# A two-layer graph network on one core: one eight-row edge gather per tile, another order of Tensor's products, and shorter stages outside the two loops

**Profile.** One profiled execution on the slowest core, in us unless ns is written; L12 is line 12 of the kernel. 1 busy time (PEld: TensorE's weight loads), 2 busy tenths in 40 slices (PEclk: granted clock), 3 DMA queues, 4 the chain that ended last, 5 costly groups with the idle time before them and its releaser, 6 DMA issues. The chain is left out here.

```text
span 5660.9 us, 72026 instructions
## 1 busy us (share of the span) xinstructions
PE 3957.0 (70%) x16615; PEld 1879.4 (33%) x16615; DVE 4836.4 (85%) x8216; ACT 3071.6 (54%) x7974; POOL 4181.1 (74%) x3896
## 2 busy tenths in 40 slices
PE   1077887787878888757777777777777777777760
PEld 1044444444444444432223323232232223222320
DVE  6278777787777877769999999999999999999986
ACT  1022222222222222217888888888888888888863
POOL 6577777777777777727777777777777777777735
PEclk7599999999999999989999999999999999999995
DMA  4133333333333333302222222222222222222224
GB/s 142 36 77 76 77 77 77 77 76 76 77 77 77 76 77 77 76 19 71 76 77 80 78 77 76 82 77 76 77 82 76 77 77 81 76 77 76 82 69 109
DMA packets 362738, 435.56 MB, mean 77 GB/s; under 512 B 180947, under 2 KB 268270, under 8 KB 362327
## 3 DMA queue, kind: packets, MB, share of 16 engines
q0 software_dynamic: 140032, 187.51, 15.3%
q1 hardware_dynamic: 222551, 246.69, 13.7%
HBM read 214.05 MB, written 219.80 MB: 77 GB/s over the span
## 5 line engine op out<-in xcount | busy, mean ns | idle before, releaser
L1062 POOL DMA_INDIRECT xg<-x1tab,edge x1712 | 1826.7, 1067 | 521.7 <-issue 517.1
L680 POOL DMA_INDIRECT bg<-btab,mt x1568 | 1688.3, 1077 | 479.3 <-issue 474.5
L813 PE MATMUL pagg<-ohh,stt 128*128 128x512 bf16 x4704 | 1699.6, 401 | 467.5 <-DVE ohh L733 467.5
L1153 PE MATMUL ps<-work,ident 128*128 128x512 f32 x3424 | 1668.0, 610 | 370.1 <-DVE work L1249 250.5
L814 PE MATMUL pagg<-ohh,stt 128*128 128x270 bf16 x4704 | 1370.1, 291 | 0.0
L1206 DVE TENSOR_TENSOR work<-pw,xg 128x1024 f32<-128x1024 f32 x856 | 911.1, 1084 | 80.6 <-DMA xg<-x1tab,edge 24.8
L1153 PEld LDWEIGHTS ps<-work,ident 128*128 128x128 f32 x3424 | 623.3, 192 | 980.0 <-issue 800.2
L776 ACT CAST joined<-rest 128x256 bf16<-128x256 f32 x196 | 79.7, 407 | 1578.8 <-DVE rest L703 1578.8
L813 PEld LDWEIGHTS pagg<-ohh,stt 128*128 128x128 bf16 x4704 | 481.2, 102 | 1146.9 <-DVE ohh L733 543.8
L1147 PE MATMUL pw<-w,et 99*128 99x512 bf16 x1712 | 527.5, 392 | 462.9 <-DVE work L1206 456.2
L1122 ACT ACTIVATE work<-work,mt 128x256 f32<-128x256 f32 x1712 | 753.7, 507 | 153.0 <-DVE work L1206 137.8
(11 more groups left out here) (246 smaller groups left out, 3598.6 us busy)
## 6 DMA issues: line engine op xcount, KB each, us to landing
ssum<-state SPq DMA_DIRECT2D x214, 512.0 KB
smax<-state SPq DMA_DIRECT2D x214, 256.0 KB
etab<-joined SPq DMA_DIRECT2D x389, 102.0 KB
xg<-x1tab,edge POOLq DMA_INDIRECT x1712
bg<-btab,mt POOLq DMA_INDIRECT x1568
e<-in_edge_attr_dram SPq DMA_DIRECT2D x392, 32.0 KB, 2.1
edge<-etab,mt POOLq DMA_INDIRECT x428, 2.7
e<-in_edge_attr_dram SPq DMA_DIRECT2D x392, 16.0 KB
```

The lines of the kernel that those rows point to most:

```text
L680: g.indirect_dma_start(bg[:, h, i, :], None, btab, bass.IndirectOffsetOnAxis(ap=mt[:, h, 0, i:i + 1], axis=0)).then_inc(gathered[h], 16)
L813: pe.matmul(pagg[:, 0, :], w, ohh[:, h, i, 0:CUT], start=False, stop=False, skip_group_check=True)
L1062: g.indirect_dma_start(xg[:, b % 4, i, :], None, x1tab, bass.IndirectOffsetOnAxis(ap=edge[:, b, i, EW - 1:EW], axis=0)).then_inc(x_in[b % ...
L1153: return pe.matmul(ps[:, i // G4, :], ident[:, :], work[:, b % 4, i, :, :, :].rearrange("p i a o -> p (i a o)"), start=False, stop=i % G4 ...
```

**Timings so far.**

| what | value |
|---|---|
| median time | 5665.98 us |
| the profiled execution's own time, and its span | 5662.67 us, 5660.9 us |
| granted TensorE clock, mean | 0.932 |
| busy share: PE, PEld, DVE, ACT, POOL | 70%, 33%, 85%, 54%, 74% |
| indirect gathers of loop 1, L1062 (`xg`) | x1712, 1067 ns each |
| indirect gathers of loop 1, L1072 (`edge`) | x428, 1045 ns each |
| longest Vector operation of loop 1, L1206 | x856, 1084 ns each |
| start of the final gathers (L1454) to the end of the span | 5542.53 to 5660.9 us |

**Task.**

```python
def layer0(x, ea8, src, dst):                        # messages x[dst] -> summed at src
    m = silu(einsum('ei,ej,ijh->eh', x[dst], ea8, Wmt) * norm) @ Wml * norm_lin
    agg = segment_sum(m, src, 6250)
    u = silu(einsum('ni,nh,ihk->nk', x, agg, Wut) * norm_u) @ Wul * norm_lin
    return x + u
x = layernorm(x + layer0(...))

def layer1(x, ea16, src, dst):                       # softmax over the edges of one dst
    e1 = (ea16 @ W_msg  + b_msg ).reshape(E, 16, 16) * x[src][:, :, None]
    e2 = (ea16 @ W_attn + b_attn).reshape(E, 16, 16) * x[src][:, :, None]
    ex = exp(e2 - segment_max(e2, dst)[dst])
    attn = ex / segment_sum(ex, dst)[dst]
    return segment_sum(e1 * attn, dst).sum(axis=1)
x = layernorm(x + layer1(...))
```

**Change tried.** The diff does six things. (1) In loop 1 one gather of eight consecutive `etab` rows replaces two gathers of four: a tile's first group lies right-aligned, ending where the second begins, and the masks follow; `etab` gets four zero rows at either end. (2) Tensor issues `total` 6 before `weigh` 4 and `total` 7 before `weigh` 6. (3) The search works on 128 partitions, in five groups of ten with three buffers instead of three of 17 with two, and starts ahead of the casts of the index words; three GpSimd fills are gone. (4) The reading back of the table and the words of the groups move into loop 0's block, where GpSimd's first gathers do not wait for them. (5) The merge and the final stage are one block: the final gathers no longer wait for the merge, and the rows of merged nodes are computed apart and scattered to `out` after the rest. (6) The last stage has five buffers instead of three, half-size products and a tree of additions instead of a reduction.

```diff
-RN = 17
+RN = 10
+NEAR = 3
+NTB = 5
-                    g.wait_ge(g_step, KNOWN_STEP[c] if c < 2 else BLOCK_STEP + (c - 1) * RN)
+                    g.wait_ge(g_step, KNOWN_STEP[c] if c < NEAR else BLOCK_STEP + (c - NEAR + 1) * RN)
...
-                sp.wait_ge(gtab_out, 16 * TN)                     # in the first block
-                sp.dma_start(gt[...], gtab...).then_inc(gtab_in, 16)
+                sp.wait_ge(gtab_out, 16 * TN)                     # in loop 0's block, after its first loads
+                sp.dma_start(gt[...], gtab...).then_inc(gtab_in, 16)
...
+                group_words()                                     # Vector, loop 0's block
                 messages(0, 0, 0)
...
-                        for k in range(2):
-                            g.indirect_dma_start(edge[:, b, k * G4:(k + 1) * G4, :].rearrange("p j c -> p (j c)"), None, etab,
-                                                 bass.IndirectOffsetOnAxis(ap=mt[:, b, k:k + 1], axis=0)).then_inc(edge_in[b % 4], 16)
+                        g.indirect_dma_start(edge[:, b, :, :].rearrange("p j c -> p (j c)"), None, etab,
+                                             bass.IndirectOffsetOnAxis(ap=mt[:, b, 0:1], axis=0)).then_inc(edge_in[b % 4], 16)
...
                         total(done, 4)
                         total(done, 5)
+                        total(done, 6)
                     if ahead:
                         weigh(ahead, 4)
                         weigh(ahead, 5)
                     if done:
-                        total(done, 6)
+                        total(done, 7).then_inc(b_summed, 1)
                     if ahead:
                         weigh(ahead, 6)
                         weigh(ahead, 7)
-                    if done:
-                        total(done, 7).then_inc(b_summed, 1)
...
+                g.indirect_dma_start(ht[:, 0, C:3 * C], None, ssum, at).then_inc(head_in, 16)
+                for b in range(NB):
+                    if b >= NTB:
+                        g.wait_ge(f_step, FS * (b - NTB + 1))
+                    for l in range(LO):
+                        g.indirect_dma_start(tab[:, b % NTB, l * D:(l + 1) * D, :, :]..., None, ssum, ...)
+                    if b == 0:
+                        g.wait_ge(nodes_made, 2)
+                        for s in range(2):
+                            g.indirect_dma_start(xm[:, s, :], None, x1tab, ...)
+                g.wait_ge(m_step, 12)
+                g.wait_ge(out_out, 48)
+                for s in range(2):
+                    g.indirect_dma_start(out, ...nodeo[:, s:s + 1]..., ym[:, s, :], None, ...)
...
-                    v.tensor_reduce(ft[:, b, :, :], t.rearrange("p (l i) o -> p l o i", i=D), AX, ALU.add).then_inc(f_step, 1)
+                    for n, half in enumerate((8, 4, 2)):
+                        v.wait_ge(f_step, FS * b + 3 + n)
+                        v.tensor_tensor(t[:, :, 0:half, :], t[:, :, 0:half, :], t[:, :, half:2 * half, :], ALU.add).then_inc(f_step, 1)
+                    v.wait_ge(f_step, FS * b + 6)
+                    v.tensor_tensor(ft[:, b, :, :], t[:, :, 0, :], t[:, :, 1, :], ALU.add).then_inc(f_step, 1)
```

More of the change, by code:

```diff
@@ L76 @@
 CUT = 512
-SAMPLE_STEP = 2
+SAMPLE_STEP = 3
 SEARCHES = (TN + 1) // RN
+assert SEARCHES * RN == TN + 1 and PL * TN >= N
 KNOWN_STEP = [SAMPLE_STEP + 1 + (n + 1) * (RN + 2) for n in range(SEARCHES)]
@@ L151, in gnn, with gsb, link, note @@
         out_out = sem("out_out")
+        aggt = sb("aggt", [128, HIP])
+        xt = sb("xt", [D, NG, 128])
+        groups = ctx.enter_context(ExitStack())
+        def gsb(name, shape, dt=F32):
+            return groups.enter_context(nc.sbuf_tensor(name, shape, dt))
+        m1 = gsb("m1", [GP, NT, MW], I32)
+        base = gsb("base", [128, 4])
+        gt = gsb("gt", [GP, GT, 4])
+        fill = gsb("fill", [GP, 4, GT])
+        grp = gsb("grp", [GP, GT])
+        pre = gsb("pre", [4, 2, 128])
+        prep = gsb("prep", [GP, 4])
+        tb = gsb("tb", [GP, GT])
+        va = gsb("va", [GP, GT, G4], BF16)
+        vb = gsb("vb", [GP, GT, G4], BF16)
+        shift = gsb("shift", [128, 128])
+        ta = gt[:, :, :].rearrange("p t c -> p (t c)").rearrange("p (c t) -> p c t", c=4)
+        g_step = sem("group_step")
+        gtab_out = sem("gtab_out")
+        gtab_in = sem("gtab_in")
+        g_pe = sem("group_pe")
+        last_in = sem("last_in")
+        pg = groups.enter_context(nc.psum_tensor("pg", [128, 2, CUT], F32))
+        count = [0]
+        def link(v, ins):
+            count[0] += 1
+            ins.then_inc(g_step, 1)
+            v.wait_ge(g_step, count[0])
+        def note(ins):
+            count[0] += 1
+            ins.then_inc(g_step, 1)
         with ExitStack() as st:
@@ L170, in gnn @@
+            node = tsb("node", [PL, TN + 1])
             iota_n = tsb("iota_n", [128, TN + 1 + GT], I32)
[L171 to L179, removed]
@@ L191, in gnn @@
[L191 to L195, removed]
+            cnt = tsb("cnt", [PL, 2, TN + 1])
+            blkf = tsb("blkf", [PL, TN + 1])
+            blki = tsb("blki", [PL, TN + 1], I32)
+            near = tsb("near", [PL, NEAR, RN, SBL], I32)
+            first = tsb("first", [PL, TN + 1])
@@ L313, in _ @@
             def _(v):
-                v.wait_ge(consts_made, 7)
+                v.wait_ge(consts_made, 2)
+                link(v, v.tensor_copy(node[:, :], iota_n[0:PL, 0:TN + 1]))
+                v.wait_ge(sample_in, 16)
+                v.tensor_copy(smp[:, :], smpi[:, :])
+                link(v, v.memset(fone[:, :], 1.0))
+                link(v, v.tensor_tensor(smpd[:, :, :], ident[0:P, 0:P].unsqueeze(2).to_broadcast([P, P, SMP]),
+                                     smp[:, :].unsqueeze(1).to_broadcast([P, P, SMP]), ALU.mult))
+                assert count[0] == SAMPLE_STEP
+                v.tensor_copy(identb[:, :], ident[:, :])
+                v.wait_ge(consts_made, 4)
+                v.tensor_copy(grp[:, :], iota_n[:, TN + 1:])
+                v.wait_ge(g_pe, 1)
+                link(v, v.tensor_copy(srow[:, :], pg[0:PL, 0, 0:P * SMP]))
+                for c in range(SEARCHES):
+                    for n in range(c * RN, (c + 1) * RN):
+                        if n >= 2:
+                            v.wait_ge(g_step, count[0] - 1)
+                        note(v.scalar_tensor_tensor(out=junk[:, n % 2, :], in0=srow[:, :], scalar=node[:, n:n + 1],
+                                                    in1=fone[:, :], op0=ALU.is_lt, op1=ALU.mult,
+                                                    accum_out=cnt[:, 0, n:n + 1]))
+                    v.wait_ge(g_step, count[0])
+                    these = slice(c * RN, (c + 1) * RN)
+                    link(v, v.tensor_scalar(blkf[:, these], cnt[:, 0, these], -1.0, 0.0, ALU.add, ALU.max))
+                    link(v, v.tensor_copy(blki[:, these], blkf[:, these]))
+                    assert count[0] == KNOWN_STEP[c]
+                assert count[0] == BLOCK_STEP
+                v.wait_ge(consts_made, 6)
                 v.tensor_copy(iota_hi[:, :], iota_i[:, 0:HI]).then_inc(meta_step, 1)
@@ L327, in _ @@
                     v.tensor_scalar(again, again, OUTSIDE, None, ALU.bitwise_or).then_inc(meta_step, 1)
[L328 to L365, removed]
                 for n in range(TN + 1):
@@ L424, in _ @@
                 v.tensor_copy(w1p[:, 2, :], w1r[:, :]).then_inc(w_step, 1)
-                v.wait_ge(gtab_in, 16)
-                for f in range(4):
-                    note(v.tensor_tensor_scan(fill[:, f, :], gt[:, :, f], gt[:, :, f], -1.0, ALU.max, ALU.max))
-                v.wait_ge(g_step, count[0])
-                link(v.tensor_copy(prep[:, :], fill[:, :, GT - 1]))
-                assert count[0] == FILL_STEP
-                v.wait_ge(g_pe, 3)
-                link(v.tensor_copy(pre[:, 0, :], pg[0:4, 0, 0:128]))
@@ L434, in _ @@
-                v.memset(pre[:, 1, 0:1], -1.0)
-                link(v.tensor_tensor_scan(pre[:, 1, 1:128], pre[:, 0, 0:127], pre[:, 0, 0:127], -1.0, ALU.max, ALU.max))
-                assert count[0] == OVER_STEP
-                v.wait_ge(g_pe, 4)
-                link(v.tensor_copy(base[:, :], pg[:, 1, 0:4]))
-                for f in range(4):
-                    note(v.tensor_scalar(fill[:, f, :], fill[:, f, :], base[:, f:f + 1], None, ALU.max))
-                v.wait_ge(g_step, count[0])
@@ L442, in _ @@
-                begin, nd, end, gfirst = (fill[:, i, :] for i in range(4))
-                aa, lowest, d1, d2 = (ta[:, i, :] for i in range(4))
-                mask = lambda lo, n: m1[:, :, lo:lo + n].bitcast(F32)
-                link(v.tensor_tensor(aa, grp[:, :], gfirst, ALU.subtract))
-                link(v.scalar_tensor_tensor(out=aa, in0=aa, scalar=float(G4), in1=begin, op0=ALU.mult, op1=ALU.add))
-                link(v.tensor_scalar(lowest, aa, float(E - G4), None, ALU.min))
-                v.tensor_copy(m1[:, :, 0:2], lowest.rearrange("p (t g) -> p t g", g=2))
```

(158 more changed lines are left out.)

386 lines of the change are left out of this document (187 added, 199 removed).

**After the run.** Run time went down by 2.1%.

The changed kernel takes 5549.46 us (median of eight runs, 5546.89 to 5552.07), the kernel before 5665.89 us (eight runs). The ratio is 0.9794, with a 95% interval of 0.9783 to 0.9804: 2.1% or 116 us faster, more than the range had allowed. The profiled execution's own time is 5549.33 us, its span 5547.6 us, 113.3 us shorter than before.

What follows compares the result with a forecast made beforehand. The prediction took Vector to bound loop 1 and GpSimd to be the chain in the first block. Gains of 37 (first block), 4 (loop 1's start), 3 (loop 1) and 29 us (tail) sum to 73, so 5593 us, range 5574 to 5612.

Steps and rivals of the forecast that it cites:

- The first block: Ahead of loop 0: GpSimd is the chain; earlier search, shorter last group and overlapped group words give 37 us.
- second term: First block: the last gather group is shorter, and one gather and one scatter drop out; 8 us.
- third term: Between last scatter and Vector's first message: group words, about 21 us, run beside loop 0's first gathers; 13 us.
- The earlier search: First block: ten counts instead of 17 and casts moved behind the search bring its first results some 16 us earlier.
- Loop 1: Vector bounds loop 1; Tensor's new order can only remove Vector's waits, at best some 19 us, counted as 3 us.
- The forecast's way to a slower kernel: Loop 1: Vector waits 0.4 us for a weight product every tile, costing 86 us, ending at 5679 us; slower: chance 0.02.
- The start of loop 1: Three edge gathers fewer come before the first xg gather; 4 us.
- The tail: After loop 1: final gathers directly follow the head gather, against added gathers and scatters; net 29 us.

**Why the prediction fell short.**

The forecast was 5593 us, at best 5574; measured were 5549.46 us. The direction was right; the gain was 116 us and not 73. The main cause of the measured outcome is that GpSimd reaches loop 0's first gather 74.2 us earlier (172.9 instead of 247.1 us) and that loop 0 is bound by GpSimd's gathers, so that 68.1 us of it reach the loop's end. (Loop 0 forms the messages, loop 1 the softmax; each goes by tiles, the first takes 196 and the second 214.) With one wait added to the changed kernel, which held GpSimd's first gather back by 34.4 us and Vector's first message by only 11.8, the kernel took 5570.19 instead of 5537.03 us, 33.2 us more.

- **The first block, forecast 37 us, measured 68.** The forecast added 16 us for a search that starts earlier, 8 us for a shorter last group and one gather and one scatter less, and 13 us for the group words, which Vector now makes in loop 0's block. GpSimd's 74.2 us are 15.6 us for the earlier search, 35.1 us between its first search gather and its last scatter (177.1 to 142.0 us), and 23.5 us from there to loop 0's first gather (36.8 to 13.3 us). The second and the third term failed.
- **The failed step, second term: 128 partitions.** The forecast read the move from 125 to 128 partitions as one gather and one scatter less and put shorter transfers at nothing. They became shorter (1213 to 964 ns and 1187 to 985 ns in the middle), and 99 of them lie on the chain. With only the partition count changed in the kernel before, the same stretch shrank by 30.1 us, the first gather of loop 0 came 30.6 us earlier and the kernel was 33 us faster. It is the largest of the parts of the 74.2 us. The Trainium skill has a reason that fits: "DMA: Bandwidth & Descriptors", "Why a DMA increments its semaphore by 16 and not by 1", says that a transfer is spread over the largest number of engines up to 16 that divides the outer dimension of both its sides, here the partition count. By that rule 125 partitions use five engines, 25 rows each, and 128 use sixteen, eight rows each. The DMA packets in the traces agree: the 50 search gathers of the changed kernel, of 1600 B per row, left 1600 packets of 4800 B and 800 of 3200 B, sixteen times two and one per gather, and the 51 before left 2006 of 4800 B and 245 of 1600 B, about five times eight and one. Why GpSimd itself was busy 0.2 us longer is not shown.
- **The failed step, third term: where the group words count.** The forecast valued them at Vector's first message. There they gave nothing: from GpSimd's last scatter to that message it was 48.2 us and is 48.4 us. But loop 0's steady tile, 11.06 us, is eight gathers with their issue gaps (8 x (1.08 + 0.30) = 11.0 us), and Vector waits for the gathers; so what counts is when GpSimd starts. Over 1000 us of loop 0 in the kernel before:

```profile
L680 POOL DMA_INDIRECT bg<-btab,mt x725 | 780.3, 1076 | 220.9 <-issue 220.0 <-DVE msg L718 0.9
```

While Vector makes the group words GpSimd gathers ahead, some three tiles, and the first 14 tiles then take 9.7 instead of 11.1 us each, about 20 us that look like a faster loop and are the head start paid out.
- **The earlier search, forecast 16 us, measured 15.6.** GpSimd's first search gather went from 33.2 to 17.6 us. This term was right.
- **Loop 1, forecast 3 us, measured 20.6.** That it is bound by Vector was right, and the eight-row gather is worth nearly nothing in it: with two gathers of four rows put back loop 1 took 2943.3 us against 2941.4. The 5.0 and 1.6 us that Vector waited for Tensor were read as at most 19 us in the whole loop and then counted as 3, without a reason. They were all in a few long tiles. Tensor's order alone, put into the kernel before, shortened the loop by 13.5 us and the kernel by 15; the old order put back in the changed kernel lengthened the loop by 16.5 us.
- **What the order of Tensor's instructions changed in loop 1.** In the kernel before, Tensor stood idle for up to 2.3 us ahead of the weight products that each tile needs last; 16 times after the loop's first nine tiles the granted clock fell to 0.5 (1.2 instead of 2.4 GHz) while these products ran, and those tiles together lasted 19.3 us longer than 13.695 us each (from the starts of their first subtraction). In the changed kernel the sum that used to come later fills part of that idle time, now at most 1.4 us; the clock falls even more often, 43 times, but 8.2 to 9.8 us into the tile, on the sums at its start. Only Scalar waits for those (2.97 us in one such tile, some 1.3 us in one at full clock), it has the time, and the 43 drops cost 4.6 us. So the drops account for 14.7 of the 20.6 us. Most of the rest lies in the loop's first nine tiles, 8.9 us longer than steady ones before and 2.4 us after; no run takes that apart, and in four other traces, with either order, it was between 1.5 and 11.4 us.
- **What goes ahead of the drops.** The Trainium skill describes a clock that falls over a wait between bursts of matmuls, time after time ("TensorE: Matmul & The Clock Gate", "HAM oscillation — how this bites in real kernels"). The trace agrees in so far as waits go ahead of the drops, 2.18 us in one of the old order and 1.21 us in one of the new, but in 1000 us of the kernel before each of the 73 tiles had such a wait, 2.1 us in the mean, and the clock fell in six of them; why in those is not shown. The runs add that a drop cost less than 0.3 us unless it landed on a product that Vector soon needed. The forecast's way to a slower kernel, 0.4 us of waiting for a weight product in every tile, did not come about: in 1000 us, 73 tiles, of the changed kernel Vector waited 1.9 us.
- **The start of loop 1, forecast 4 us, measured 3.6** (from the layer norm's last operation to the first product, 25.9 to 22.3 us). Right: with two gathers of four rows put back in the changed kernel the stretch from the last message to the first product was 118.4 us, against 113.1 us on the same chip with one (and Tensor's old order, which works only behind it).
- **The tail, forecast 29 us, measured 22.** The final gathers do start 32.3 us earlier, counted from the end of loop 1, as forecast. What was mis-sized is the price at the end, forecast as 7 us for the added gathers and scatters against 1 or 2 us given back. From the start of the last gather to the end it was 32.2 us and is 45.8 us. Of these 13.6 us, 9.5 come behind the start of the last store of the output (2.3 to 11.9 us), where the two scatters wait for its landing; the other 4.1 us are Vector's, which now also does the merge beside the last stage and has two and a half tiles of 9.7 us left when the last gather starts. This is read from the trace and was not tried.

**What to carry to other kernels.**

Ask of a loop which engine's start sets its end, before valuing what comes ahead of it: a head start of the engine that bounds the loop was worth nearly its full length here (33.2 us of 34.4), though the others joined late. Small waits of the bounding engine are worth a look one by one, since a sum per 1000 us can be a few long tiles with one cause. And where indirect transfers queue on GpSimd, try them on 128 partitions, even if some carry nothing.

**What the runs showed of the hardware.**

An indirect gather of rows of 400 words took 1213 ns in the middle over 125 partitions and 948 ns over 128, a scatter of four words 1187 and 982 ns, with only the partition count changed, three of them carrying nothing; the 101 transfers together moved the next stage by 30.6 us.

How long an indirect gather keeps GpSimd busy goes by what Vector does beside it, and not by what is gathered. In 1000 us of loop 1 in the changed kernel those that started beside Vector's edge products (L1222) took 947 ns in the mean (219 gathers), those beside the first maximum (L1235) 1433 ns (73), and those beside the attention products (L1265) 1772 ns (73). In the kernel before, where either kind can fall at the same place in the tile, edge gathers took 1432 ns beside the first maximum and gathers of node rows (`xg`) 1433 ns. The reason is not shown. So the mean of one line, 979 or 1145 ns for `xg`, tells where in the tile its gathers fall. A gather of eight rows of edges took GpSimd hardly longer than one of four rows (949 and 946 ns in the middle).

A granted clock of 0.5 for 3.4 us cost a tile from 0 to 1.5 us according to the product it landed on: 16 drops cost 19.3 us in one order of Tensor's instructions, 43 drops 4.6 us in another.
